# Attention on one core: each weighting moved between the two row products of a later block

**Profiler page.** The page is one execution under the profiler, slowest core; times in us unless marked ns, Lnnn a source line. Parts: engine busy times, 40 slices in busy tenths (PEclk is TensorE's granted clock), DMA queues, the critical chain, the costliest instruction groups (busy, mean ns, idle before and its releaser), DMA issues. The chain is left out here.

```text
span 1969.4 us, 41131 instructions
## 1 busy us (share of the span) xinstructions
PE 1752.2 (89%) x15515; PEld 748.7 (38%) x15515; DVE 1264.0 (64%) x3179; ACT 1045.7 (53%) x1967; POOL 347.0 (18%) x332
## 2 busy tenths in 40 slices
PE   5866899999999999999989999997389987999998
PEld 2331222222222222222224444443189874444443
DVE  1447888888888888878515778865556653434431
ACT  0330477777777777767564555554133332555554
POOL 1222000000000000000101356556102343000000
PEclk9975799999999999989799999998799997999999
DMA  4624012121212121100237674530110002242241
GB/s 183 225 79 72 7 35 47 34 47 32 50 29 47 35 44 37 42 23 21 44 69 137 129 138 93 112 69 3 50 56 13 1 1 45 55 92 52 54 81 30
DMA packets 88785, 118.68 MB, mean 60 GB/s; under 512 B 30620, under 2 KB 71670, under 8 KB 86542
## 3 DMA queue, kind: packets, MB, share of 16 engines
q1 hardware_dynamic: 83994, 106.87, 25.6%
q0 software_dynamic: 3104, 8.72, 1.2%
q10 hardware_dynamic: 1492, 0.46, 0.1%
HBM read 97.19 MB, written 18.82 MB: 59 GB/s over the span
## 5 line engine op out<-in xcount | busy, mean ns | idle before, releaser
L843 ACT ACTIVATE b_prob<-b_p_s 128x512 f32<-128x512 f32 x1104 | 570.4, 603 | 292.9 <-PE b_p_s L1012 276.2
L866 DVE TENSOR_REDUCE b_m<-b_p_m 128x1 f32<-128x1024 f32 x512 | 604.1, 1219 | 124.0 <-PE b_p_s L1012 89.3
L1012 PE MATMUL b_p_s<-b_q,b_k 51*64 51x512 bf16 x2048 | 350.2, 403 | 10.4 <-ACT b_prob L843 10.4
L967 PE MATMUL b_p_m<-b_k,b_q 48*64 48x512 bf16 x1656 | 301.7, 421 | 53.5 <-DMA b_k<-qk_scr 22.4
L1040 PE MATMUL b_p_o<-b_prob,v_all 128*9 128x512 f32 x2304 | 305.9, 614 | 0.9
L967 PEld LDWEIGHTS b_p_m<-b_k,b_q 48*64 48x64 bf16 x1656 | 75.1, 108 | 374.8 <-DVE b_m L866 233.7
L1414 ACT ACTIVATE d_hidden<-d_p_z 128x704 f32<-128x704 f32 x192 | 135.0, 754 | 102.1 <-PE d_p_z L1324 101.8
L1414 ACT ACTIVATE n_hidden<-n_p_z 128x704 f32<-128x704 f32 x192 | 135.0, 754 | 99.4 <-PE n_p_z L1324 99.2
L821 POOL DMA_DIRECT2D sum_scr<-b_sums x48 | 26.3, 548 | 756.8 <-ACT b_sums L833 756.8
L1552 DVE TENSOR_TENSOR d_xg<-d_xd,d_c_wide 128x352 f32<-128x352 f32 x192 | 113.1, 625 | 67.1 <-PE d_p_z L1324 31.7
L1324 PE MATMUL d_p_z<-d_xg,d_w 64*128 64x352 f32 x768 | 142.0, 485 | 0.6 <-DVE d_xg L1552 0.6
(11 more groups left out here) (356 smaller groups left out, 2157.5 us busy)
## 6 DMA issues: line engine op xcount, KB each, us to landing
d_c_wide<-d_c_scr SPq DMA_DIRECT2D x48, 704.0 KB, 13.3
m_x_all<-n_c_scr SPq DMA_DIRECT2D x48, 352.0 KB, 8.6
xt<-in_x SPq DMA_DIRECT2D x16, 1024.0 KB, 8.9
sum_scr<-b_sums POOLq DMA_DIRECT2D x32, 256.0 KB, 2.3
b_q<-qk_scr SPq DMA_DIRECT2D x96, 66.0 KB
qk_scr<-a_qk_part SPq DMA_DIRECT2D x24, 256.0 KB, 2.8
k_rate<-rate_scr SPq DMA_DIRECT2D x8, 528.0 KB, 4.8
b_k<-qk_scr SPq DMA_DIRECT2D x16, 198.0 KB
```

The costliest lines, as they stand in the source:

```text
L843: nc.scalar.activation(prob[:, U % PR_RING, 0:w], p_s[:, U % S_RING, 0:w], ACT.Exp, scale=float(D) ** -0.5).then_inc(exp_done, 1)
L866: nc.vector.tensor_reduce(m3[:, x, 0:1], p_m[:, s, :, :].rearrange("p k n -> p (k n)"), axis=AX.X, op=ALU.max).then_inc(rows_free, 1)
L967: last = nc.tensor.matmul(out[e:e + 64, k, :], q[:, t * P + e:t * P + e + 64], keys[:, k * WIDE:k * WIDE + WIDE], start=True, stop=True)
L1012: last = nc.tensor.matmul(out[e:e + 64, :], k_st[s][r, q, jt * P + e:jt * P + e + 64], q_st[s][r, q, a * WIDE:a * WIDE + WIDE], start=True ...
```

**Starting point.**

| | before |
|---|---|
| time, median of 3 runs | 1966.84 us (1962.52 to 1996.5) |
| the profiled execution, time | 1971.2 us |
| its span | 1969.4 us |
| busy: TensorE matmul / VectorE / ScalarE | 1752.2 / 1264.0 / 1045.7 us |
| granted TensorE clock, mean | 0.941 |
| 400 to 550 us (attention): TensorE / VectorE / ScalarE busy | 136.01 / 126.75 / 109.12 of 150 us |
| granted clock there | 1.00 |

**Computes.**

```python
dots = jnp.einsum('bhid,bhjd->bhij', q, k) * scale
attn = jax.nn.softmax(dots, axis=-1)
out = jnp.einsum('bhij,bhjd->bhid', attn, v)
```

**Modification.** The list `BLOCK_END` is replaced by a table `WEIGH_AT` that names for each unit which weightings follow it. Block n - 2 is weighted after the second unit of block n. Around the text units: block 6 and 7 after the second unit of blocks 8 and 9, the first text unit after the last of block 9, block 8 after the last of block 10, block 14 at the second text unit, block 15 at the second tail unit, the second text unit and the tail in blocks 0 and 1 of the next half batch. One row product moves from the second tail unit to block 14. The copies of the sums follow the weightings. The work itself is the same.

```diff
--- before.py
+++ after.py
@@ -666,7 +666,12 @@
         GROUPS = [u for u in range(US) if UNITS[u][0] < 2 and UNITS[u][1] < FULL and UNITS[u][2] == 0]
         TEXT = [u for u in range(US) if UNITS[u][0] < 2 and UNITS[u][1] == FULL]
         TAIL = [u for u in range(US) if UNITS[u][0] == 2]
-        BLOCK_END = [u for u in LAST if u + 1 not in TEXT and u not in TAIL[:-1]]
+        WEIGH_AT = {GROUPS[n] + 1: [("block", n - 2)] for n in list(range(2, 8)) + list(range(11, 16))}
+        WEIGH_AT.update({GROUPS[8] + 1: [("block", 6)], GROUPS[9] + 1: [("block", 7)], GROUPS[9] + 3: [("text", 0)], GROUPS[10] + 3: [("block", 8)],
+                         TEXT[1]: [("block", 14)], TAIL[1]: [("block", 15)], GROUPS[0] + 1: [("text", 1)], GROUPS[1] + 1: [("tail", t) for t in range(3)]})
+        unit_of = {**{("block", n): (u, u + QUAD) for n, u in enumerate(GROUPS)}, **{("text", a): (u, u + 1) for a, u in enumerate(TEXT)},
+                   **{("tail", t): (u, u + 1) for t, u in enumerate(TAIL)}}
+        BEFORE = [step for u in (GROUPS[0] + 1, GROUPS[1] + 1) for step in WEIGH_AT[u]]
         SLOTS, alone, paired, turn_sums_at = [], {}, {}, {}
 
         def slot(j, x):
@@ -700,7 +705,7 @@
                     turn_sums_at[len(SLOTS)] = j // HG - 1
                 if n == 8:
                     by_itself_at(US * j + TEXT[0], j + 1, TEXT_KEYS)
-                for at in range(0, 2 if n in (12, 14) else 4, 2):
+                for at in range(0, 2 if n == 12 else 4, 2):
                     paired_at(U + at, j + 1 + y // FULL_ROWS, y % FULL_ROWS)
                     y += 1
                 if n == 8:
@@ -710,7 +715,7 @@
                     by_itself_at(U + 3, j // HG - 1, JOIN)
                 if n == 13:
                     by_itself_at(U + 3, j + 1, TURN)
-            for u in TAIL[:-1]:
+            for u in TAIL[:1]:
                 by_itself_at(US * j + u, j + 1 + y // FULL_ROWS, y % FULL_ROWS)
                 y += 1
         slot_of = {step: X for X, step in enumerate(SLOTS)}
@@ -841,9 +846,9 @@
                     if U >= PR_RING:
                         act.wait_ge(pv_done, U - PR_RING + 1)
                     nc.scalar.activation(prob[:, U % PR_RING, 0:w], p_s[:, U % S_RING, 0:w], ACT.Exp, scale=float(D) ** -0.5).then_inc(exp_done, 1)
-                    if u in (0, 4) and j:
-                        copy_sums(SUMS * j - (2 if u == 0 else 1))
-                    if u == END[0] + 4:
+                    if u in (2, 6) and j:
+                        copy_sums(SUMS * j - (2 if u == 2 else 1))
+                    if u == GROUPS[10]:
                         copy_sums(SUMS * j)
                     if j == NQ - 1 and u == 26:
                         soften(0)
@@ -1052,11 +1057,9 @@
             for j, x in alone[-1]:
                 rows(j, x)
             pe.wait_ge(sums_clear, 1)
-            pending, block = [], []
             for j in range(NQ):
                 b, p = divmod(j, HG)
                 pe.wait_ge(max_in[p], MAX_IN * (b + 1))
-                lo = 0
                 for u in range(US):
                     U = US * j + u
                     for h, x, k in paired[U]:
@@ -1066,6 +1069,9 @@
                     for step in paired[U]:
                         piece(*step)
                     score(j, u)
+                    if u in TAIL:
+                        for step in WEIGH_AT.get(u, ()):
+                            weigh(j, *unit_of[step])
                     for step in alone[U]:
                         rows(*step)
                     if j == NQ - 1 and u == 4:
@@ -1077,15 +1083,14 @@
                         logits(0)
                     if j == NQ - 1 and u == 40:
                         turn_gates(0)
-                    if u in LAST:
-                        block.append((j, lo, u + 1))
-                        lo = u + 1
-                    if u in BLOCK_END:
-                        for group in pending:
-                            weigh(*group)
-                        pending, block = block, []
-            for group in pending:
-                weigh(*group)
+                    if u not in TAIL:
+                        for step in WEIGH_AT.get(u, ()):
+                            if step not in BEFORE:
+                                weigh(j, *unit_of[step])
+                            elif j:
+                                weigh(j - 1, *unit_of[step])
+            for step in BEFORE:
+                weigh(NQ - 1, *unit_of[step])
 
 
 def moe_phase(g, c, pre, E, H, w1_arg, b1_arg, w2_arg, b2_arg, gate_w, gate_b, keep, acc, send, feed, place):
```

**After the run.** Run time went up by 0.51%.

| | before | after |
|---|---|---|
| median of 37 runs | 1972.04 us | 1984.44 us |
| fastest | 1962.52 us | 1965.49 us |
| ratio to before, 95% interval | 1 | 1.0051 [1.0031, 1.0071] |
| the profiled execution: time, span | 1971.2, 1969.4 us | 1994.01, 1992.2 us |
| its mean granted TensorE clock | 0.941 | 0.918 |

The change made the kernel 0.5% slower, 10 us by the ratio, where 13 us less were forecast. The profiled execution of after is one of its longer ones, so that it shows the loss enlarged (22.8 us more span). Ratios leave out the runs that are more than 1.5% above the fastest of their kernel.

A forecast was written before the change was run, and what follows sets the result against it. The prediction took attention to be bound by a ring of VectorE, TensorE and ScalarE, 2.42 us a block. It summed 1967 - 11 (split double weighting) - 2 (join) = 1954 us, range 1932 to 1972.

The forecast's parts named there:

- A plain block wins nothing, four units remain between two weightings: In plain attention blocks, moving the weighting by half a block was claimed to win nothing: the 2.42 us a block stay.
- The split of the double weighting at the text units wins 0.7 us in each half batch, 11 us in all: After block 8, removing the 1.91 us double weighting, behind which VectorE idled 1.47 us, was estimated to win 11 us in all.
- The end of a half batch wins 0.7 us and gives about the same back: Around block 14 and the tail, waits of 0.67 and 1.20 us shrink some 0.7 us; weightings round the tail's row cancel that.
- About 2 us are won at the join: Where the projection is joined, no longer followed by a weighting, some 2 us were to be won.
- The sum, 13 us less: Whole kernel: 11 us from the split double weighting and 2 us at the join, from 1967 to 1954 us.
- The strongest way to slower: Split weightings around two text blocks and tail each add some 0.5 us VectorE wait: 1.3 us lost per half batch, 1977 us.

**Why the prediction was wrong.**

The main cause of the slower kernel is TensorE's clock. The change took the weightings of block 7 and of the first text unit (1.91 us of matmuls) from the place where TensorE waits for VectorE's text rows and put nothing there. TensorE then worked 0.20 of 1.60 us, and the granted clock fell from 2.4 to 1.2 GHz within 1 us behind that pause in six half batches of the profiled execution, where before it fell there in two. With the longer stretches behind the joined projection and in the last half batch the time at half clock rose from 55.6 to 143.2 us between 215 and 1060 us. Over all executions the median of the mean granted clock fell from 0.941 to 0.925. With the weightings at the text units alone put back, the ratio to the kernel before fell from 1.0051 [1.0031, 1.0071] to 0.9973 [0.9942, 1.0003], with the clock at 0.9335. With all weightings left in their changed places and both pauses at the text rows filled with surplus matmuls it fell to 0.9957 [0.9919, 0.9995], with the clock at 0.9355. The second run keeps the order and VectorE's waits and only adds work, so the main cost is the idle TensorE and not the new order.

The timed runs show the two effects apart. Four executions of the kernel before with a mean clock of 0.935 or 0.936 took 1978.62 to 1981.39 us, and five of the changed kernel with the same clock took 1965.49 to 1969.37 us: at one clock the new order is some 12 us faster. The mean clock doesn't hold all of the rest, as with both pauses filled the kernel took 1973.48 us at 0.930 and the changed kernel 1975.64 and 1977.07 us.

The Trainium skill, page "TensorE: Matmul & The Clock Gate", section "What's actually happening", says that TensorE's clock is throttled by default and that activity releases it. By that rule a pause that replaces work can cost more than its own length; the trace agrees, as weightings behind the pause took 1.55 and 1.68 us instead of 1.04.

The steps of the prediction:

- *A plain block wins nothing, four units remain between two weightings.* Right. In long stretches of row maxima VectorE stays at 1.21 us a row (13.36 us for 11 after the change, 14.49 us for 12 before).
- *The split of the double weighting at the text units wins 0.7 us in each half batch, 11 us in all.* Wrong, and this is the step that failed. At full clock, from the reduction of the text rows to the maxima split VectorE needed 11.45 us before (535.62 to 547.07) and 11.50 us after (538.75 to 550.25): the wait of 1.47 us fell apart into waits of 0.64, 0.31 and 0.31 us and gave nothing back. With it put back the same stretch took 11.32 us. The prediction even said that TensorE would wait there for VectorE instead, and priced that wait, 0.93 us, at zero. With the weightings put back there the kernel was 15 us faster, some 3 us of it by the order (0.18 us in each half batch) and the rest where the clock fell.
- *The end of a half batch wins 0.7 us and gives about the same back.* Wrong in size: it gives nothing back. From the turned maxima to the text keys' reduction VectorE needed 29.94 us before (501.86 to 531.80) and 29.22 us after (506.05 to 535.27), 0.72 us won in each half batch. This, with a further 0.1 us elsewhere, is the whole gain of a plain half batch, 48.63 to 47.79 us.
- *About 2 us are won at the join.* Right at full clock: a half batch with the join took 1.92 us more than a plain one before (50.55 and 48.63) and 1.57 us more with the changed order (49.36 and 47.79, read with both pauses filled, since the changed kernel has no such half batch at full clock). That is 0.35 us in seven, 2.4 us.
- *The sum, 13 us less.* At full clock the order wins 16 x 0.84 + 2.4, about 16 us, an estimate from these half batches. That this is near 13 is luck, as the two wrong terms nearly cancel: the text units won nothing, and the end of the half batch won the 0.7 us that was expected of them. The comparison at one clock above gives 12 us. What was left out altogether is the clock, which by these estimates took 22 to 26 us: from 12 to 16 us won to 10 us lost.
- *The strongest way to slower: a VectorE wait of 0.5 us more at each of the split weightings, 1977 us.* One of the places and the size were near, the mechanism was not, so that the 10 us of loss it gives are luck: longer waits of VectorE at the text units came only where the clock was halved. In the changed kernel a half batch with the join took 50.80 us with one stretch of 3.4 us, and 54.63 us with one of 3.4 and one of 10.2 us, against 49.36 us with none. With both pauses filled and a stretch of 10.2 us alone it took 53.05 us. So the stretches cost about 1.4 and 3.7 us.

Not settled: why the clock fell at the text units in six half batches, though the others have the same pauses, and which of the two pauses lets it fall. With the second one alone filled, four surplus row pieces behind the last text row, the ratio was 0.9991 [0.9958, 1.0025], but its profiled execution, its longest, still had six stretches of 3.4 us at the text units. Nor is it settled how much of the long stretches behind the join follows from the pauses 40 us earlier. The changed kernel had six stretches there, four of them of 10.2 us; with the weightings put back there were three, of 6.8 us at most, with the second pause filled two of 3.4 us, and with both filled three of 10.2 us. Each of these counts is of one profiled execution.

**What to carry to other kernels.**

Where VectorE sets the pace, TensorE's waits look free, but work that fills such a wait may be what keeps TensorE at 2.4 GHz: before moving matmuls out of a wait, look at what is left in it, and read the granted clock in windows of a microsecond behind it. When a gain at full clock is seen in some periods and others of the same order are longer, compare the durations of the same matmuls before looking for a new wait. Surplus matmuls with an unread result, put into the wait, tell the clock from the order. And several executions of both kernels, compared at the same mean clock, show what the order alone is worth.

**What the runs showed of the hardware that was not expected.**

A short stretch of little work, TensorE busy 0.20 of 1.60 us with matmuls on both sides, was followed by a clock of 0.50 in the changed kernel. The same pause from 539.1 to 540.0 us of the same execution, of 0.94 us behind one of 0.59 us, left the clock at 1.00, so it depends on more than the pause. The clock also fell without the longer pause: before the change at 636 us, behind a wait of 0.52 us and in the midst of the double weighting, which took 2.77 us instead of 1.91.

A busy engine need not get its clock back soon. The windows view of the changed kernel in the last half batch:

```profile
985.00:1036.00 51.00, 51.00 (x256) 9.14 (x260) 4.96 (x41) 25.90 (x51) 0.54 (x1) 0.50 0.16 36
```

TensorE is busy all 51 us, at half clock. The Trainium skill, page "TensorE: Matmul & The Clock Gate", section "Seeing it yourself", warns that the clock's records can be unreliable and should be cross-checked. Here they hold, as its timeline in that stretch shows:

```profile
1004.96 1.90 PE L1045 MATMUL b_p_o<-b_prob,v_all 128*9 128x512 f32 x8
```

Eight weighting matmuls take 1.90 us, against 1.04 us at full clock.

The order of the change can be fast: one execution with only the second pause filled took 1950.54 us at a mean clock of 0.946, while six executions of the kernel before at 0.944 or more on the same chip took 1965.47 to 1968.44 us.
